# Two graph layers on one core: ScalarE's order of terms and high weights in the first half-head and in the second layer's attention

## The edit

In the first half-head (steps 1 to 6) ScalarE makes the two terms of step s + 1 right behind the exponential of step s, ahead of the high weights of step s. In the second layer the two terms of a step are split into two functions. At step 0 the high weights go ahead of both terms of step 1; at every later step n the flat term (`tb2`) of step n + 1 stays ahead of the high weights of step n, and the steep one (`ta2`) now goes behind them. No instruction is added or removed.

```diff
                     if s is not None and not (first and s == 0):
                         exponential(act, at, j + 1, s, negated=first)
+                    if s is not None and first and 1 <= s < NT - 1:
+                        second_terms(act, s + 1)
                     if s is not None and not (first and s == 0):
                         weights_high(act, at, j + 1, s, par)
-                    if s is not None and first and 1 <= s < NT - 1:
-                        second_terms(act, s + 1)
...
             act.activation(tb2[:, n % 2, :], abr[hf][:, 1, :], ACT.Relu, scale=-1.0, bias=lc2[:, 2, s:s + 1])                .then_inc(t_tb, 1)
+
+        def negated_steep(act, n):
+
+            hf, s = divmod(n, NT)
             act.activation(ta2[:, n % 2, :], abr[hf][:, 0, :], ACT.Relu, scale=-1.0, bias=lc2[:, 3, s:s + 1])                .then_inc(t_tb, 1)
...
                 if n == 0:
                     act.activation(abr[0][:, 0, :], ps[:, 7, :], ACT.Copy).then_inc(t_abk, 1)
-                if n + 1 < 2 * NT:
+                elif n + 1 < 2 * NT:
                     negated_terms(act, n + 1)
                 act.wait_ge(t_p, n + 1)
                 act.activation(p2h[hf][:, s, :], tb2[:, n % 2, :], ACT.Copy).then_inc(t_ph, 1)
+                if n == 0:
+                    negated_terms(act, 1)
+                if n + 1 < 2 * NT:
+                    negated_steep(act, n + 1)
```

## The program it belongs to

```python
h = (x @ W).reshape(n, H, C)
alpha_s = jnp.einsum('nhc,hc->nh', h, a_s)
alpha_d = jnp.einsum('nhc,hc->nh', h, a_d)
e = jax.nn.leaky_relu(alpha_s[src] + alpha_d[dst], 0.2)
m = jax.ops.segment_max(e, dst, num_segments=n)
e = jnp.exp(e - m[dst])
denom = jax.ops.segment_sum(e, dst, num_segments=n)
out = jax.ops.segment_sum(h[src] * (e / (denom[dst] + EPS))[:, :, None], dst, num_segments=n)
```

## Where the time went without the edit

| what | value |
|---|---|
| median of 3 runs | 1748.65 us (1748.45 to 1752.27) |
| profiled execution | 1748.07 us, span of the trace 1746.3 us |
| TensorE matmul (PE) busy | 1714.1 us (98%) |
| VectorE (DVE) busy | 1398.0 us (80%) |
| ScalarE (ACT) busy | 877.9 us (50%) |
| chain that ended last | PE 87%, DVE 6%, ACT 4% |
| granted TensorE clock, mean | 0.998 of full speed |

### Its profile

The page is one execution under the profiler, slowest core; times in us unless marked ns, Lnnn a source line. Parts: engine busy times, 40 slices in busy tenths (PEclk is TensorE's granted clock), DMA queues, the critical chain, the costliest instruction groups (busy, mean ns, idle before and its releaser), DMA issues.

```text
span 1746.3 us, 23672 instructions
## 1 busy us (share of the span) xinstructions
PE 1714.1 (98%) x8766; PEld 903.8 (52%) x8766; DVE 1398.0 (80%) x2457; ACT 877.9 (50%) x1288; POOL 2.4 (0%) x12
## 2 busy tenths in 40 slices
PE   8999999899999999999999999999999999999999
PEld 3444444444454544545454544545454544579659
DVE  8989669888888888888878888888888877678821
ACT  5989665735363544535354544545353443458220
POOL 0000000000000000000000000000000000000000
PEclk9999999999999999999999999999999999999999
DMA  7444651322141313233133413223141314401001
GB/s 265 146 145 135 258 218 44 109 70 70 64 103 49 115 25 109 55 103 73 61 94 94 115 30 104 55 79 73 61 108 44 103 39 140 148 1 40 19 28 64
DMA packets 133747, 159.60 MB, mean 91 GB/s; under 512 B 21704, under 2 KB 98040, under 8 KB 132992
## 3 DMA queue, kind: packets, MB, share of 16 engines
q1 hardware_dynamic: 131504, 151.79, 28.7%
q10 hardware_dynamic: 2128, 6.29, 0.9%
HBM read 151.15 MB, written 6.91 MB: 91 GB/s over the span
## 4 chain that ended last, share of the span: by engine, by line
PE 87%; DVE 6%; ACT 4%; DMA 1%; issue 1%; ACTq 0%; SPq 0%; DVEq 0%
PE ps L1975 27%; PE ps L2008 20%; PE ps L1995 20%; PE ps L1864 9%; PE ps L2152 4%; PE ps L2160 3%; PE ps L1920 2%; DMA xt<-in_x_dram 1%; PE ps L1844 1%; PE ps L2096 1%; DVE ta L1182 1%; ACT tb L1729 1%; DVE junk_m L734 1%; ACT ta L1730 0%; ACT xh L1487 0%
## 5 line engine op out<-in xcount | busy, mean ns | idle before, releaser
L1975 PE MATMUL ps<-p_high,xh 128*128 128x512 f16 x720 | 273.7, 380 | 0.0
L1975 PE MATMUL ps<-p_low,xh 128*128 128x512 f16 x720 | 273.6, 380 | 0.0
L1975 PE MATMUL ps<-p_high,xl 128*128 128x512 f16 x720 | 273.5, 380 | 0.0
L1864 PE MATMUL ps<-dst_hot,src_hot 128*128 128x512 f16 x1024 | 224.9, 382 | 9.5 <-DVE dst_hot L759 8.6
L1995 PE MATMUL ps<-z_high,w_high 128*128 128x512 f16 x576 | 218.3, 379 | 7.8 <-DVE w_low L932 5.9
L1995 PE MATMUL ps<-z_high,w_low 128*128 128x512 f16 x576 | 218.3, 379 | 0.0
L1995 PE MATMUL ps<-z_low,w_high 128*128 128x512 f16 x576 | 218.3, 379 | 0.0
L1574 ACT ACTIVATE z_high<-work 128x512 f16<-128x512 f32 x96 | 60.6, 632 | 229.2 <-DVE work L924 229.2
L1864 PEld LDWEIGHTS ps<-dst_hot,src_hot 128*128 128x128 f16 x1024 | 100.0, 98 | 134.1 <-DVE src_hot L757 10.2
L1561 ACT ACTIVATE p_high<-tb 128x512 f16<-128x512 f32 x126 | 79.5, 631 | 143.5 <-DVE tb L888 143.5
L2008 PE MATMUL ps<-w_high,h_high 128*128 128x512 f16 x760 | 139.0, 326 | 0.9 <-DVE w_low L937 0.9
(11 more groups left out here) (266 smaller groups left out, 2886.0 us busy)
## 6 DMA issues: line engine op xcount, KB each, us to landing
w_raw<-in_L_gnn_W_dram SPq DMA_DIRECT2D x192, 384.0 KB, 3.6
wv<-in_L_gnn_W_dram SPq DMA_DIRECT2D x48, 384.0 KB, 3.8
work<-in_L_gnn_W_dram SPq DMA_DIRECT2D x12, 768.0 KB, 6.6
wv<-in_L_gnn_W_dram SPq DMA_DIRECT2D x12, 768.0 KB, 6.2
as_row<-logit_rows SPq DMA_DIRECT2D x16, 512.0 KB, 5.3
ab_rows<-ab_dram SPq DMA_DIRECT2D x15, 512.0 KB, 4.1
arow<-in_L_gnn_a_src_dram SPq DMA_DIRECT2D x8, 384.0 KB, 4.9
arow<-in_L_gnn_a_dst_dram SPq DMA_DIRECT2D x8, 384.0 KB, 6.2
```

The source lines that it names most:

```text
L1864: mm = pe.matmul(ps[:, b, :], src_hot[:, c % RING, b * P:(b + 1) * P], dst_hot[:, c % RING, :], start=(j == 0), stop=(j == CG - 1))
L1975: mm = pe.matmul(bank[(k + 1) % 2], a[:, s, kk], b[j][:, s, :], start=(s == 0 and n == 0), stop=(s == NT - 1 and n == 2))
```

## Measured

The edit hardly moved the run time (+0.33%).

Over 8 runs of each kernel, the changed kernel took 1756.74 us (1754.72 to 1758.31) and the kernel before 1749.90 us (1747.97 to 1752.56). The ratio is 1.0033, with a 95% interval of 1.0024 to 1.0042: slower by about 5.8 us (4.2 to 7.3) by that ratio; the two medians lie 6.84 us apart. The profiled execution of the changed kernel took 1756.62 us and has a span of 1754.8 us.

What follows compares the result with a forecast made beforehand. TensorE fills most of the span, but ScalarE and VectorE's ping-pong paces both changed places. Second-layer losses 0.9 + 3.6 + 4.4, nearly 9 us, less 2 gained in the half-head: 7 us slower, 1755.3 us, between 1751.3 and 1758.3.

Steps and rivals of the forecast that it cites:

- The loop of the early steps: Second layer: high weights stand inside the loop through low weights, both terms and minimum; 0.6 us more in six steps, 3.6.
- The loop of the later steps: Second layer: steep term starts only after exponential, product and high weights; about 0.74 us more in six steps, 4.4 in all.
- Step 0: First step of the second layer: both terms are pushed back behind the high weights, costing 0.9 us.
- The mis-sized term: High weights in the second layer's early and later loops, taken at 0.62 us; claimed 0.6 and 0.74 us more a step.
- Both loop terms: Second layer's early-step loop, 3.6 us lost, and later-step loop, 4.4 us lost.
- The first half-head: Two terms fit into ScalarE's 1.83 us idle stretch; about 1 us gained in each of two steps, about 2 us.
- The other side: Second layer's attention: TensorE paces it and absorbs the longer loop, giving about 1745.8 us; no chance of its own.

## Afterwards

### Why the prediction was right

The prediction was 1755.3 us, 6.7 us above the 1748.65 known then, as 9 lost in the second layer less 2 gained in the first half-head. The measured loss is 5.8 us (4.2 to 7.3) by the ratio, which leaves open whether it is over 0.3%. The traces give its two parts as 7.82 lost and 2.20 us gained, a net of 5.62. The two medians lie 6.84 us apart; that this is nearer to the forecast than the two parts are is luck and not the merit of its sum.

The main cause: in the second layer's attention, the next step's steep term was moved behind the high weights, and that puts the high weights into the loop of ScalarE and VectorE that paces the sixteen steps. With the second layer's order alone the kernel took 1755.16 us where the kernel before took 1747.11 beside it (a ratio of 1.0044, 1.0030 to 1.0058), and the stretch from its first row product to the degrees took 78.10 us instead of 70.28. With only step 0 reordered, and the terms ahead of the high weights from then on, it took 71.12 us. With the flat term moved behind the high weights as well, it took 87.1. The period of a later step (steps 8 to 15, from exponential to exponential) goes with the number of ScalarE instructions that stand between the product and the minimum: 2.75 us with both terms ahead, 3.39 with the steep one behind, 4.01 with both behind.

**The loop of the early steps.** The prediction held that the loop from low weights over flat term, steep term and minimum would grow by 0.6 us in each of six steps (2 to 7). It grew by 0.52 on average, which is what VectorE's wait for the steep term grew by (from 0.85 to 1.37 us). The six steps lost 3.11 us instead of 3.6.

**The loop of the later steps.** The prediction added 0.74 us to six of the later steps and nothing to the two that have VectorE's extra work. The mechanism was right: those two keep their 3.57 us, and VectorE rather than ScalarE ends them. The size was a little high: six steps lost 0.64 each, 3.86 us instead of 4.4.

**Step 0.** The prediction said 0.9 us; with the new order in this step alone the stretch grew by 0.84. The high weights of step 0 come 0.9 us earlier by this, but that is worth nothing. TensorE's first product of the attention stands behind 20 filler products of 4.9 us and so came only 0.12 us earlier (6.52 us behind the stretch's start instead of 6.64), and TensorE then waited 0.28 us for the low weights.

**The mis-sized term.** Both loop terms took the high weights at their duration in the row, 0.62 us. What an instruction costs the one behind it on ScalarE is the distance of the starts: in the changed kernel the steep term starts 0.53 us after the high weights (1589.37 to 1589.90). In the later steps that makes 0.66 + 0.69 + 0.04 + 0.53 = 1.92 us from the exponential to the steep term (start of the exponential to start of the product, the product, the handover, the high weights) and not the 1.28 + 0.74 = 2.02 of the prediction. By the traces step 0, the early and the later steps sum to 0.85 + 3.11 + 3.86 = 7.82 us, where 0.9 + 3.6 + 4.4 = 8.9 were predicted. The Trainium skill (Perfetto Trace Analysis, DVE / Act Engine Instruction) says that a reported end includes the write's acknowledgement, while the next instruction may begin its prefetch once the engine has finished executing. The trace agrees in the overlap, with starts 0.53 us apart behind an instruction reported as 0.63 us long; the acknowledgement itself it does not show.

**The first half-head.** Predicted 2 us, in two steps, with nothing from the first (its second term waits for the first sum of weights) and nothing from the last ones (VectorE's own pace). The stretch from its first hidden product to the second half-head's denominator went from 52.66 to 50.46 us, and with that order alone to 50.47. Measured from the stretch's start, VectorE's first operation on a tile came 0.16 us later in the first step, 0.85 us earlier in the next, 1.87 in the one after, and the end is 2.20 earlier. By the measured times alone this gain is not settled: the half-head's order alone gave a ratio of 0.9992 (0.9983 to 1.0001).

**The other side.** That TensorE would pace the second layer and absorb the longer loop did not happen. Its waits there went from a few tenths to 4.6 us for low weights and from 1.7 to 3.8 us for the sums that free its banks. TensorE was busy for 67.6 of 70.3 us before, and yet ScalarE and VectorE set its pace: once their loop became longer, it had to wait for them.

**What stays open.** In the changed kernel's profiled execution the long middle took 3.47 us more. TensorE waited there on the low parts of the weight matrices, and ScalarE waited 28.8 us in all on the loads of these matrices instead of 15.1; on the page, DMA has 4% of the chain that ended last instead of 1%. With either part of the change alone the middle was as before (1188.94 and 1189.02 us against 1189.01, with 12.9 and 12.7 us of ScalarE's waits). I take it for that execution's own, since 7.82 - 2.20 = 5.62 us already gives the measured ratio, but this is not shown: that execution lies at the changed kernel's median (1756.62 us against 1756.74), so the others may hold such a delay as well, while the profiled one of the kernel before lies 1.8 us under its median. Why the loads were late, and how often they are in either kernel, was not tried.

### What to carry to other kernels

Before an instruction is moved ahead of another on an in-order engine, find the loop that passes through that engine and count which instructions stand in it: work that fills a wait inside the loop is free, as the two terms in a 1.83 us wait were here; the same kind of swap that puts an instruction into the part of the loop where nothing hides it adds its whole start-to-start time to every step that this loop paces, as the high weights did ahead of the steep term. Do not hurry the result that another engine consumes next (the high weights for TensorE) at the price of the result that the loop needs to go on (the steep term). When summing such a loop, use distances of starts on one engine, and durations only where another engine waits for the end.

### What the runs showed of the hardware that was not expected

TensorE's granted clock fell where the longer loop made it wait more often. In the second layer's stretch it was 1.00 before, 0.96 and 0.98 with the steep term behind the high weights, and 0.92 with both terms behind. With both behind, TensorE itself ends the stretch: from the last exponential to the degrees it takes 15.1 us (1618.38 to 1633.45) where it takes 13.9 in the kernel before and in the changed one; in the first 6.6 us of that the granted clock is 0.74 instead of 1.00, and TensorE no longer waits for VectorE ahead of the degrees.

The same wait does not always have the same price. In the first half-head of the changed kernel a wait of 2.09 us was followed by products at the lower of the clock's two levels, 1.2 GHz. In the kernel with the half-head's order alone the same wait, just as long, was followed by products at full clock. In the timelines of TensorE, changed kernel first:

```profile
315.22 0.58 PE L2003 MATMUL ps<-z_high,w_high 128*128 128x512 f16 x1 [2.09 <-ACT work L1591]
316.03 0.63 PE L2003 MATMUL ps<-z_high,w_low 128*128 128x512 f16 x1
```

```profile
315.97 0.38 PE L1995 MATMUL ps<-z_high,w_high 128*128 128x512 f16 x1 [2.09 <-ACT work L1591]
```

A wait of 3.06 us eleven us later was followed by products at full clock in the kernel before (326.60, 0.39 us), and by products at the lower one in the kernel with only step 0 of the second layer reordered (325.59, 0.61 us), whose first half-head is the same. In this place the lower clock cost nothing, because VectorE paced the stretch. With the new order it took 50.46 us with the lower clock and 50.47 without, as TensorE's next wait for VectorE shrank from 2.0 to 0.4 us; with the old order it took 52.65 us with the lower clock and 52.66 without.
